# A selective-scan kernel: the rows of B spread over the partitions four states at a time, with new orders of all engines

### What is the reference?

```python
proj = u @ W_x.T
d_in, Bm, Cm = jnp.split(proj, [D_INNER, D_INNER + D_STATE], axis=-1)
delta = jax.nn.softplus(d_in @ W_dt.T + b_dt)
dA = jnp.exp(delta[..., None] * A)
dBu = delta[..., None] * Bm[:, :, None, :] * u[..., None]
def step(state, inp):
    dA_t, dBu_t, c_t = inp
    state = state * dA_t + dBu_t
    y_t = jnp.einsum('bdn,bn->bd', state, c_t)
    return (state, y_t)
y = jnp.transpose(ys, (1, 0, 2)) + u * D
...
x = x + ga * _L0_attn_ref(h, ...)                       # this scan
x = x + gb * _L0_ffn_ref(layernorm_mod(x), ...)         # 128-512-512-512-128, gated, gelu
x = x + ga * _L1_attn_ref(layernorm_mod(x), ...)        # gated linear recurrence in blocks of 16
x = x + gb * _L1_ffn_ref(layernorm_mod(x), ...)         # 8 experts, top 2
```

### What does the change do?

The scratch tensor for B is laid out by chunk, then state, then time, so that the rows of four states of one chunk lie side by side. One transfer now spreads four of them (4 KB on each partition, 512 KB in all) where four transfers spread 1 KB on each partition. There are three slots of four rows, and a slot is loaded again when all four `dbu` that read it are done; a `dbu` waits for the transfer of its whole group. The lists of all engines are new: "D" issues 16 `b` instead of 64 and puts the weights elsewhere among them, and the lists of the other engines hold the same steps in another order. Of those only "D" is shown.

```diff
--- before.py
+++ after.py
@@ -68,7 +68,8 @@
 
 RING = 5
 PRODS = 5
-SLOTS = 6
+SLOTS = 3
+GROUP = 4
 
 NEAR = ()
 
...
     "D": """
-w.5 w.0 x.1 w.3 wm w.7 x.2 bout.0 w.4 b.0 b.1 b.3 w.6 x.3 b.2 w.1 b.4 b.6 b.5 b.7 bout.1 b.8 b.11 b.9 b.10 b.13
-b.12 b.15 b.14 b.19 b.16 w.2 b.17 b.18 b.20 b.22 b.21 b.24 b.23 b.27 b.25 bout.2 b.28 b.26 b.33 b.29 b.32 b.31
-b.30 b.34 bout.3 b.37 b.39 b.36 b.40 b.35 b.42 b.38 b.44 b.41 b.43 b.47 b.45 b.48 b.46 b.49 b.50 b.52 b.51 b.53
-b.55 b.54 b.58 b.59 b.56 b.57 b.62 b.63 b.60 b.61 st.1 st.0 st.2 st.3
+w.3 x.1 w.5 w.1 bout.0 x.3 x.2 b.0 b.1 w.2 wm b.3 b.2 bout.1 w.4 b.4 b.5 bout.2 b.6 w.6 b.7 b.8 w.0 b.9 bout.3
+b.10 b.11 b.13 w.7 b.12 b.15 b.14 st.1 st.2 st.0 st.3
 """
 }
 
@@ -186,8 +184,13 @@
 
 
 TICKS = [(c, n, t0, count) for c, (t0, count) in enumerate(CHUNKS) for n in range(NS)]
+DA_BANKS = (0, 1)
 C_BANKS = (2, 3)
 Y_BANKS = (4,) * NC
+
+
+def group(g):
+    return [len(NEAR) + g * GROUP + i for i in range(GROUP)]
 
 
 def b_of(k):
@@ -220,7 +223,9 @@
 def occupants(plan, banks):
 
     end = NS * NC - 1
-    last = {end % 2: ("sc", end, ND - 1), (end - 1) % 2: ("sc", end - 1, ND - 1)}
+    last = {}
+    for k in range(end - 2, end + 1):
+        last[DA_BANKS[k % len(DA_BANKS)]] = ("sc", k, ND - 1)
     for k in (end - 1, end):
         last[C_BANKS[k % len(C_BANKS)]] = ("prod", k)
     for r, (c, *_) in enumerate(RESTS):
@@ -300,7 +305,7 @@
         state = sb("state", [P, RING, ND, TMAX])
         carry = sb("carry", [P, NS, ND])
         prod = sb("prod", [P, PRODS, ND, TMAX])
-        b_sb = sb("b_sb", [P, SLOTS, TMAX])
+        b_sb = sb("b_sb", [P, SLOTS, GROUP * TMAX])
 
         yg = u
         ssq = sb("ssq", [P, 6, L // P])
@@ -333,7 +338,7 @@
         wt = sb("wt", [P, nt_all, EXPERTS, SHARE])
 
         bank = [ctx.enter_context(nc.psum_tensor(f"bank{i}", [P, 512], F32)) for i in range(8)]
-        b_rows = nc.dram_tensor("b_rows", (NS, L), F32, kind="Internal").ap()
+        b_rows = nc.dram_tensor("b_rows", (1, NS * L), F32, kind="Internal").ap()
 
         def part(tile, at, name, n=None, i=0):
             a, width = at[name]
@@ -385,7 +390,7 @@
             return bank[banks[step]][:, 0:n]
 
         def da_of(k, d):
-            return bank[k % 2][:, 256 * d:256 * d + TICKS[k][3]]
+            return bank[DA_BANKS[k % len(DA_BANKS)]][:, 256 * d:256 * d + TICKS[k][3]]
 
         def c_of(k):
             return bank[C_BANKS[k % len(C_BANKS)]][:, 0:TICKS[k][3]]
@@ -408,7 +413,10 @@
             return s[where[step][0], step[0]]
 
         def far(k):
-            return k - len(NEAR)
+
+            q = k - len(NEAR)
+            return q // GROUP, q % GROUP
+
 
         def shares_y(q, c):
 
@@ -429,7 +437,9 @@
                     if kind == "bout":
                         c = step[1]
                         sp.wait_ge(*done("bcf", c))
-                        sp.dma_start(cut(b_rows, c), cut(bcf[0:NS, :], c)).then_inc(b_rows_out[c], 16)
+                        t0, T = CHUNKS[c]
+                        rows = b_rows[0:1, NS * t0:NS * (t0 + T)].rearrange("o (n t) -> (o n) t", t=T)
+                        sp.dma_start(rows, cut(bcf[0:NS, :], c)).then_inc(b_rows_out[c], 16)
                     elif kind == "x":
                         c = step[1]
                         sp.dma_start(cut(x_in, c), cut(x, c)).then_inc(ld[f"x{c}"], 16)
@@ -442,14 +452,16 @@
                         sp.dma_start(tile[:, k * width:(k + 1) * width], source[:, k * width:(k + 1) * width]).then_inc(
                             ld[f"{name}_{k}"], 16)
                     elif kind == "b":
-                        k = step[1]
-                        c, n, t0, T = TICKS[k]
+                        g = step[1]
+                        c, n, t0, T = TICKS[group(g)[0]]
                         sp.wait_ge(b_rows_out[c], 16)
-                        q = far(k)
-                        if q >= SLOTS:
-                            sp.wait_ge(*done("dbu", k - SLOTS))
-                        sp.dma_start(b_sb[:, q % SLOTS, 0:T], b_rows[n:n + 1, t0:t0 + T].to_broadcast([P, T])).then_inc(
-                            b_full[q % SLOTS], 16)
+                        if g >= SLOTS:
+                            for k in group(g - SLOTS):
+                                sp.wait_ge(*done("dbu", k))
+                        at = NS * t0 + n * T
+                        sp.dma_start(b_sb[:, g % SLOTS, 0:GROUP * T],
+                                     b_rows[0:1, at:at + GROUP * T].to_broadcast([P, GROUP * T])).then_inc(
+                            b_full[g % SLOTS], 16)
                     elif kind == "st":
                         r = step[1]
                         sp.wait_ge(*done("x4", r))
@@ -787,9 +799,9 @@
                         act.wait_ge(*done("del", c, d))
                     else:
                         act.wait_ge(*done("del", c))
-                    if k >= 2:
+                    if k >= len(DA_BANKS):
                         for i in range(ND):
-                            act.wait_ge(*done("sc", k - 2, i))
+                            act.wait_ge(*done("sc", k - len(DA_BANKS), i))
                     nc.scalar.activation(da_of(k, d), delta[:, d, t0:t0 + T], ACT.Exp,
                                          scale=neg_a[:, d * NS + n:d * NS + n + 1]).then_inc(mine(step), 1)
 
@@ -912,15 +924,15 @@
                         last = nc.gpsimd.tensor_copy(carry[:, n, :], state[:, (k - NS) % RING, :, T - 1])
                     elif kind == "dbu":
                         c, n, t0, T = TICKS[k]
-                        q = far(k)
+                        g, i = far(k)
                         pool.wait_ge(*done("du", c))
-                        pool.wait_ge(b_full[q % SLOTS], 16 * (q // SLOTS + 1))
+                        pool.wait_ge(b_full[g % SLOTS], 16 * (g // SLOTS + 1))
                         if k >= RING:
                             pool.wait_ge(*done("prod", k - RING))
                             if k - RING + NS < NS * NC:
                                 pool.wait_ge(*done("car", k - RING + NS))
                         last = nc.gpsimd.tensor_tensor(state[:, k % RING, :, 0:T], du[:, :, t0:t0 + T],
-                                                       b_sb[:, q % SLOTS, None, 0:T].to_broadcast([P, ND, T]), ALU.mult)
+                                                       b_sb[:, g % SLOTS, None, i * T:(i + 1) * T].to_broadcast([P, ND, T]), ALU.mult)
                     elif kind == "pp":
                         T = TICKS[k][3]
                         pool.wait_ge(*done("prod", k - 1))
```

More of the change, by code:

```diff
@@ L105 @@
-ao.3@2 tr.2.4@6 cen.3.4@2 lg.2@6 e1.2.0@1 e1.2.1@4 tr.3.4@2 e1.1.1@6 sw.1@2 lg.3@7 sw.2@3 e1.3.1@1 e1.3.0@6
-cb.2@3 cb.1@2 sw.3@6 cb.0@0 cb.3@6
+icen.0@5 wcf.1@6 wcf.0@7 modp@6 itr.0@5 dtf.0@6 conv.0.1@5 conv.0.0@7 icen.1@5 bc.0@7 dtf.1@6 dt.0.0@6 dt.0.1@7
+icen.2@5 itr.1@7 c.0 c.1 conv.1.1@7 conv.1.0@6 c.3 y0.0 c.2 ys.1 icen.3@6 ys.0 bc.1@7 c.4 outf@7 ys.2 dt.1.0@5
+c.6 c.5 itr.2@7 c.7 ys.5 dt.1.1@5 ys.4 ys.3 c.8 conv.2.1@6 c.9 conv.2.0@5 c.10 ys.6 c.11 c.13 c.12 ys.10 itr.3@7
+ys.7 ys.8 bc.2@5 ys.9 c.14 ys.11 dt.2.0@5 dt.2.1@6 c.16 c.15 mod2@7 ys.13 ys.12 conv.3.0@6 c.18 ys.14 z.2.0@5
@@ new lines @@
+c.17 ys.15 z.0.0@7 conv.3.1@5 c.20 y0.1 c.19 ys.17 ys.20 c.22 ys.19 ys.16 z.1.0@5 dt.3.1@7 c.21 ys.18 z.3.0@6
+c.24 c.23 dt.3.0@6 c.25 ys.21 turn.0@5 c.26 ys.24 ys.23 ys.22 ys.25 c.27 cen.0.0@5 ys.27 c.28 ys.26 c.29 ys.28
+bc.3@6 c.30 c.31 ys.29 tr.0.0@5 ys.30 ys.31 c.33 turn.1@6 cen.0.1@5 y0.2 cen.1.0@6 c.32 ys.32 tr.1.0@6 tr.0.1@5
+c.34 cen.1.1@6 c.35 gate.0.0@5 gate.0.3@7 tr.1.1@6 ys.34 c.36 gate.1.2@6 ys.33 ys.35 gate.1.1@6 up.0.3@7 c.37
+c.38 up.1.2@5 ys.36 c.39 gate.1.3@6 gate.1.0@7 ys.39 gate.0.2@5 c.41 gate.0.1@7 up.0.0@6 up.1.3@5 up.0.2@7 ys.38
@@ new lines @@
+c.40 up.0.1@5 up.1.1@6 up.1.0@7 ys.40 ys.41 c.43 ys.37 h1.0.2@5 c.42 h1.0.3@7 c.44 ys.42 c.45 h1.1.1@6 h1.1.3@7
+c.46 h1.1.2@5 h1.0.1@7 ys.45 c.48 c.47 ys.43 h1.0.0@6 ys.44 h1.1.0@7 c.50 c.49 h2.0.2@6 h2.0.0@5 ys.46 c.51 c.52
+ys.47 h2.0.1@6 y0.3 turn.2@7 ys.48 c.53 ys.51 ys.49 c.54 cen.2.0@7 ys.50 h2.0.3@6 h2.1.1@5 tr.2.0@7 c.56 ys.54
+ys.52 c.55 h2.1.2@7 cen.2.1@5 c.58 ys.56 ys.53 c.57 h2.1.3@6 h2.1.0@5 c.59 ys.57 ys.55 ys.58 c.60 ys.59 tr.2.1@7
+c.61 down.0@5 down.1@6 c.62 ys.60 gate.2.1@5 ys.61 gate.2.3@7 c.63 gate.2.2@0 up.2.2@1 ys.62 up.2.3@5 ys.63
@@ new lines @@
+cen.1.2@6 gate.2.0@3 up.2.0@2 turn.3@4 up.2.1@3 cen.0.2@5 cen.3.0@4 h1.2.2@1 h1.2.3@2 h1.2.1@1 tr.0.2@5 tr.3.0@4
+h1.2.0@0 cen.3.1@1 cen.0.3@5 h2.2.0@0 h2.2.2@4 h2.2.3@1 tr.3.1@6 h2.2.1@5 tr.0.3@6 up.3.2@1 gate.3.0@4 up.3.3@5
+gate.3.2@6 gts.0@0 gate.3.1@2 gate.3.3@6 tr.1.2@3 up.3.1@7 up.3.0@2 down.2@6 h1.3.1@1 cen.2.2@6 h1.3.3@2
+h1.3.0@1 ao.0@3 h1.3.2@2 cen.1.3@1 cen.0.4@3 h2.3.1@2 tr.2.2@6 h2.3.2@0 h2.3.3@6 h2.3.0@3 cen.2.3@0 tr.0.4@1
+down.3@3 tr.1.3@1 lg.0@6 cen.3.2@3 gts.1@1 tr.2.3@6 tr.3.2@3 gts.2@6 cen.3.3@3 e1.0.0@1 tr.3.3@3 ao.1@6 gts.3@3
@@ L107 @@
```

(69 more changed lines are left out.)

55 lines of the change are left out of this document (removed).

### Where does the old version spend its time?

One profiled execution on the slowest core, in us unless ns is written; L12 is line 12 of the kernel. 1 busy time (PEld: TensorE's weight loads), 2 busy tenths in 40 slices (PEclk: granted clock), 3 DMA queues, 4 the chain that ended last, 5 costly groups with the idle time before them and its releaser, 6 DMA issues. The chain is left out here.

```text
span 274.8 us, 4719 instructions; the slowest of 8 cores (265.6 to 274.8 us)
## 1 busy us (share of the span) xinstructions
PE 227.3 (83%) x1170; PEld 183.6 (67%) x1170; DVE 175.5 (64%) x355; ACT 195.1 (71%) x451; POOL 126.7 (46%) x175
## 2 busy tenths in 40 slices
PE   1779865887957759998958688999999999986995
PEld 1457643767746537786837467888888888864774
DVE  2300434979966997887969997989540200268894
ACT  4126964959883899998969999999638543677550
POOL 3111035859839987656598866751031200225200
PEclk9999995597797997999995999999999999999999
DMA  7860896561895103124132213200000000000002
GB/s 152 213 259 1 106 69 183 51 75 43 131 41 73 60 22 101 24 61 72 39 84 51 67 31 80 76 1 4 0 0 2 0 0 2 0 0 1 4 0 76
DMA packets 12970, 15.51 MB, mean 56 GB/s; under 512 B 1616, under 2 KB 11664, under 8 KB 12944
## 3 DMA queue, kind: packets, MB, share of 16 engines
q1 hardware_dynamic: 12512, 14.91, 28.9%
q10 hardware_dynamic: 432, 0.30, 0.4%
HBM read 14.62 MB, written 0.59 MB: 55 GB/s over the span
## 5 line engine op out<-in xcount | busy, mean ns | idle before, releaser
L922 POOL TENSOR_TENSOR state<-du,b_sb 128x512 f32<-128x512 f32 x64 | 80.7, 1271 | 40.9 <-DMA b_sb<-b_rows 26.0
L1074 DVE TENSOR_TENSOR_SCAN state<-bank,carry,state 128x256 f32<-128x256 f32 x96 | 66.3, 734 | 12.7 <-POOL state L922 7.9
L793 ACT ACTIVATE bank<-delta,neg_a 128x256 f32<-128x256 f32 x128 | 55.1, 468 | 14.6 <-DVE state L1074 13.7
L686 ACT ACT_TABLE_LOAD x37 | 47.5, 1283 | 2.8 <-issue 2.1
L1082 DVE TENSOR_TENSOR prod<-state,bank 128x512 f32<-128x512 f32 x64 | 41.7, 668 | 2.3 <-PE bank L579 2.1
L932 POOL TENSOR_TENSOR root<-ssq,minus_half 128x2 f32<-128x2 f32 x20 | 14.4, 718 | 62.2 <-ACT xn L690 62.2
L584 PE MATMUL bank<-C,prod 128*128 128x128 f32 x256 | 39.7, 296 | 1.5 <-DVE prod L1082 1.5
L584 PEld LDWEIGHTS bank<-C,prod 128*128 128x128 f32 x256 | 33.6, 155 | 5.2 <-DVE prod L1082 2.4
L480 PE MATMUL bank<-h,H 128*128 128x256 f32 x128 | 30.3, 383 | 1.6 <-ACT xn L697 1.0
L480 PE MATMUL bank<-hc,W 128*128 128x256 f32 x96 | 28.6, 416 | 2.6 <-ACT hc L815 1.3
L480 PE MATMUL bank<-g,H 128*128 128x256 f32 x128 | 30.3, 382 | 0.4 <-ACT hc L815 0.3
(11 more groups left out here) (141 smaller groups left out, 338.4 us busy)
## 6 DMA issues: line engine op xcount, KB each, us to landing
b_sb<-b_rows SPq DMA_DIRECT2D x64, 128.0 KB, 4.2
H<-in_h SPq DMA_DIRECT2D x4, 512.0 KB, 9.5
W<-in_w SPq DMA_DIRECT2D x2, 482.0 KB, 12.6
g<-in_wmod SPq DMA_DIRECT2D x1, 640.0 KB, 11.3
h<-in_prep SPq DMA_DIRECT2D x1, 512.0 KB, 7.5
W<-in_w SPq DMA_DIRECT2D x2, 256.0 KB, 9.3
out<-xr SPq DMA_DIRECT2D x4, 128.0 KB, 1.8
x_in<-in_x SPq DMA_DIRECT2D x3, 128.0 KB, 10.7
```

The lines of the kernel that those rows point to most:

```text
L686: nc.scalar.preload_act_table_set(table[0])
L793: nc.scalar.activation(da_of(k, d), delta[:, d, t0:t0 + T], ACT.Exp, scale=neg_a[:, d * NS + n:d * NS + n + 1]).then_inc(mine(step), 1)
L922: last = nc.gpsimd.tensor_tensor(state[:, k % RING, :, 0:T], du[:, :, t0:t0 + T], b_sb[:, q % SLOTS, None, 0:T].to_broadcast([P, ND, T]), ...
L1074: last = nc.vector.tensor_tensor_scan(tile, da_of(k, d), tile, carry[:, n, d:d + 1] if c else 0.0, ALU.mult, ALU.add)
```

### How long did it take before?

| | |
|---|---|
| device time, median (lowest to highest) | 278.29 us (278.25 to 279.41) |
| the profiled execution's own time | 276.6 us |
| span of its slowest core, core 1 | 274.8 us |
| spans of the 8 cores | 265.6 to 274.8 us |
| mean granted TensorE clock of core 1 | 0.938 |
| busy in the span: TensorE, ScalarE, VectorE, GpSimd | 83%, 71%, 64%, 46% |
| DMA packets of core 1 | 12970, of which 11664 at 512 B or more but under 2 KB |

### What did the forecast say?

No engine was taken as full in the stage of the ticks, with TensorE full behind it; idle waits for rows give the gain: 278.3 - 9.4 + 2 = 270.9 us, less 0.9 for the clock: 270.0 us, range 263.5 to 277.5 us.

### Did it help?

The kernel now needs 7.0% less time.

| | before | after |
|---|---|---|
| median device time | 278.27 us | 258.9 us |
| the profiled execution's own time | 276.6 us | 258.78 us |
| span of its slowest core | 274.8 us (core 1) | 256.8 us (core 3) |
| spans of the 8 cores | 265.6 to 274.8 us | 250.6 to 256.8 us |
| mean granted clock of the slowest core | 0.938 | 0.98 |

The ratio of after to before is 0.9299, with a 95% interval of 0.9251 to 0.9346: 7.0% faster, 19.4 us by the medians. In some executions one die runs at a lower clock throughout; they are left out of every ratio here, and of one experiment (grouped transfers with 1 KB packets) only two executions remain, and its trace is read on core 4, whose die ran at its usual clock. Medians of kernels from different chips differ by more than a microsecond, so kernels are compared by their ratios to the kernel before on their own chip.

The account below looks back on a forecast made before the run.

Parts of the forecast that it names:

- Where the time goes: Stage of the ticks, 34 to 170 us: no engine full, so gain from idle time; TensorE's work from 170 to 240 us stays.
- Why rows came late: First chunk: a row landed behind weights; the new queue moves 640 KB of modulation weights and a 512 KB piece behind first rows.
- The size of the saved waits: VectorE's scans in the stage of the ticks: four waits, 13.1 us together, of which 9.4 us counted as saved.
- 2 us for new waits: Stage of the ticks: taken off the gain, as ScalarE is nearly as busy as VectorE and the new order makes waits.
- the first wait: VectorE's scans, first chunk, 2.89 us: 1 us saved, since B is computed as before and 512 KB must land.
- the wait of 3.61 us: Fourth counted standstill of VectorE's scans in the stage of the ticks: half of it, 1.8 us, counted as saved.
- The start of the ticks: First chunk: its B is computed as before, so only 1 us of the scans' first wait is saved.
- The clock: TensorE in the stage of the ticks: idling less early, it may be granted a higher clock; 0.9 us allowed.
- The rival: Stage of the ticks: group slots, lumpier weights and TensorE's same backlog bring saved waits back as others; 280.5 us, slower 0.11.

### Why was the prediction right in direction and too small?

**The main cause is the layout of the scratch tensor, which the prediction did not consider.** In the kernel before, the rows of B of one chunk lie 4 KB apart in DRAM. With only that changed (rows 1 KB apart; old transfers of one row, old slots, all old lists) the kernel took 262.44 us against 278.58 us for the kernel before on the same chip, a ratio of 0.9408 (0.9351 to 0.9465). That is 5.9% of the 7.0% that the whole change brought. The longest landing of an early row fell from 13.1 to 16.1 us to 6.7 to 9.0 us over the eight cores, in an unchanged queue. The 4 KB packets are not the point: with the new layout, a DMA list that keeps four rows together, and still 1 KB packets and six slots, the kernel took 261.64 us (ratio 0.9373), and with 4 KB packets and twelve slots besides 261.87 us (ratio 0.9366).

**Where the time goes: right.** The prediction read the stage of the ticks (from the first to the last `dbu`, GpSimd's product with a row of B) as the one with room, and the part behind it as full work of TensorE that stays. The stage shrank by 14.7 us, the ticks began 3.3 us sooner, and the part behind took 89.20 us in both kernels.

**Why rows came late: wrong.** The prediction said that a row landed behind weights in the queue, and that moving weights and grouping rows would cure it. With only the DMA list regrouped, so that no weight lies among the first four rows, the kernel took 270.46 us (ratio 0.9773): less than half of the gain, and on core 4 the four rows still landed 6.4 to 13.3 us after issue. The queue's order mattered with the old layout (2.3%); with the new one the same regrouped list changed the ratio only from 0.9408 to 0.9373, which the intervals don't resolve. The Trainium skill, page "DMA: Bandwidth & Descriptors", section "Queues, rings and completion order", says that each DMA engine takes the descriptors of a ring in order; the landings of 6.4, 9.4 and 13.3 us (shortest, median, longest) of four transfers issued within 1.3 us agree with that. The same page, section "Latency and other measured facts", reports slow transfers where rows of a DRAM tensor lie a large power of two apart, and advises to pad the distance or to lay them out contiguously; the slow pitches that it names are 2 MiB and more, which no run here has; the direction agrees with 262.44 against 278.58 us for rows 1 KB and 4 KB apart.

**The size of the saved waits: mis-sized.** The prediction counted four waits of VectorE for `dbu` (2.89, 2.96, 3.64 and 3.61 us, 13.1 us in all), took 9.4 us of them as saved, and took off 2 us for new waits. In the page of the kernel before, the two groups of scans wait 7.9 and 10.0 us for GpSimd, 17.9 us in all: four more waits stood in VectorE's timeline, and were left out.

```profile
60.66 1.85 DVE L1074 TENSOR_TENSOR_SCAN state<-bank,state 128x256 f32<-128x256 f32 x3 [0.50 <-POOL state L922]
113.71 0.75 DVE L1074 TENSOR_TENSOR_SCAN state<-bank,carry,state 128x256 f32<-128x256 f32 x1 [0.75 <-POOL state L922]
127.64 1.39 DVE L1074 TENSOR_TENSOR_SCAN state<-bank,carry,state 128x256 f32<-128x256 f32 x2 [1.28 <-POOL state L922]
140.41 2.03 DVE L1074 TENSOR_TENSOR_SCAN state<-bank,carry,state 128x256 f32<-128x256 f32 x3 [2.29 <-POOL state L922]
```

Two of the four (0.75 and 2.29 us) are no waits for a row. GpSimd's own timeline shows that it had just waited for steps of VectorE:

```profile
111.80 0.31 POOL L912 COPY carry<-state 128x2 f32<-128x2 f32 x2 [1.91 <-DVE state L1074]
137.88 3.73 POOL L922 TENSOR_TENSOR state<-du,b_sb 128x512 f32<-128x512 f32 x3 [2.69 <-DVE prod L1082]
```

So 14.9 of the 17.9 us follow rows that GpSimd waited for. Past the first wait, 14.5 us went away, where the prediction had 8.4 us; half of the wait of 3.61 us was written off, and all of it went. New waits for decays and for the rows of C took back 3.0 us, close to the 2 us allowed; fewer small waits and 1.8 us less work of VectorE in the stage gave about as much.

**The start of the ticks: a wrong reason, and too small.** The prediction took 1 us of the first wait as saved, on the ground that B of the first chunk would be computed as before. It was not: with the new lists SyncE sent B of the first chunk to DRAM at 20.8 us and not 26.5 us, and the new list of TensorE has fewer steps of the later chunks ahead of the one that computes it. The wait itself grew from 2.89 to 4.54 us, as VectorE is ready sooner, but the ticks begin at 31.3 us and not 34.6 us. With the old lists of the engines and the new transfers they begin at 35.6 us, and the kernel took 261.87 us (ratio 0.9366); against the whole change (ratio 0.9299) that leaves about 2 us for the new lists. The two ratios have intervals that overlap, so the earlier start is shown by the traces rather than by the times. The new lists with the old transfers made the kernel slower: 287.18 us in its fastest execution, against 279.64 us.

**The clock: rightly kept small.** The prediction allowed 0.9 us for a higher clock. TensorE's busy time fell by 12.7 us with the granted clock rising from 0.938 to 0.98, and it is tempting to book that as the gain. But the clock follows from the waits: with the layout alone changed, and no step of TensorE, its granted clock rose from 0.936 to 0.962 over the eight cores to 0.960 to 0.980, and its busy time on the slowest core fell from 227.3 to 218.5 us. In the kernel before, this is TensorE's timeline:

```profile
139.63 0.60 PE L584 MATMUL bank<-C,prod 128*128 128x128 f32 x4
143.48 0.58 PE L617 MATMUL bank<-C,xn 128*128 128x128 f32 x2 [3.25 <-ACT xn L697]
```

and this its granted clock (column behind the busy time):

```profile
136.00:140.00 4.00, 4.00 (x30) 1.00 0.28 46
140.00:144.00 4.00, 0.75 (x6) 0.95 0.36 103
144.00:148.00 4.00, 3.36 (x12) 0.50 0.51 89
```

It stands idle for 3.25 us and then runs at half clock, 1.2 GHz of 2.4. It waits for ScalarE, which had waited 1.74 us for VectorE's scans; those are the scans that waited 2.29 us for GpSimd. The Trainium skill, page "TensorE: Matmul & The Clock Gate", section "What's actually happening", calls the lower clock the default that activity releases; the rows agree. What the lower clock costs is small, as VectorE sets this stage: at a clock of 0.92 in the stage, it lasted 149.5 us with twelve slots and the old layout, but 136.3 us with the new transfers and the old lists, and 136.3 us again in the kernel after at a clock of 0.98. With matmuls of zeros added to the kernel before, its clock rose to 0.975 to 0.994, VectorE still waited 16.7 us for GpSimd, and the kernel took 282.97 us against 279.64 us; the added matmuls made waits of their own, so that run alone doesn't exclude a small gain from the clock.

**The rival: it showed in part.** The other side was that a group holds its slot until its fourth product and blocks its first until 512 KB are there. The median group landed in 4.4 us, but the early ones were slower: with the new transfers and the old lists of the engines the quicker of the first two took 7.2 to 8.9 us over the eight cores, and the first `dbu` started at 33.1 to 36.4 us, against 30.6 to 34.9 us in the kernel before, about 2 us later in the mean. The shorter stage outweighed it.

What stays open is why rows 4 KB apart are slow. The writing of the first chunk's rows landed 1.4 or 1.5 us after issue with either layout on all eight cores, so the delay is in reading them; but no run changed the pitch to other values or padded it, and none excludes that the tensor's place in DRAM moved with its shape. No run has grouped transfers with the old layout either, so the runs show that the layout alone brings most of the gain, and not that there is no other way to it.

### What carries over to other kernels?

When small transfers from DRAM land late, compare the landing times of the same transfers before blaming the queue's order, and try the address pattern of the source: here it was a change of three statements and was worth 5.9%, more than twelve slots in place of six (0.7%), a regrouped DMA list (2.3%), or 4 KB packets in place of 1 KB (about 0.7%), of which the first and the last are within the noise. Add up all the waits of the engine that sets a stage, small ones too, and look at what each of them hangs on: the four largest gave 13.1 us of 17.9 us, and 3.0 us of the rest hung on no transfer. A rise in the granted clock can be the result of waits that went away; ask whether TensorE was the last to arrive in that stage.

### What did the runs show of the hardware?

- Reads of 1 KB rows that are 4 KB apart in a DRAM tensor, each broadcast to 128 partitions on all eight cores, landed up to 16.1 us after issue; with rows 1 KB apart up to 9.0 us, in the same queue, with the same packets. The quickest landed in 2.8 to 2.9 us with either. The write of the first chunk's 16 rows landed in 1.4 or 1.5 us with either.
- The issue of one such transfer on SyncE, usually 0.32 to 0.45 us, lasted up to 6.5 us with the old layout, where earlier transfers were slow, and up to 2.8 us with only the layout changed. The next transfer was issued only behind it, at 36.8 us on the slowest core before.
- One transfer of 512 KB in 4 KB packets landed in a median of 4.4 us, about as fast as one of 128 KB in 1 KB packets (4.2 us) in the kernel before; with the layout alone changed, 128 KB took 3.0 to 4.0 us in the median over the cores.
